# Cross-attention and FFN block on one core: rest keys and values of all batches made in the prologue, later batches scaled on VectorE

## The chip, the cores and the metric

The kernel runs on one core of a Trainium2 chip. The metric is the device time of one execution in microseconds (us). TensorE (PE) multiplies, VectorE (DVE), ScalarE (ACT) and GpSimd (POOL) do the elementwise work, SyncE (SP) issues most DMAs. Each engine works through its own instructions in order, and the engines meet by semaphores.

## What is computed

```python
x = x + xattn(layernorm(x), ctx)            # x: 4 x 1024 x 256, ctx: 4 x 154 x 256
x = x + ffn(layernorm(x))
# xattn: 16 heads of 16; q and k are normalized per head (ln_g, ln_b), q * 0.5
q, k, v = x1 @ Wq.T, ctx @ Wk.T, ctx @ Wv.T
out = softmax(norm(q) @ norm(k).T) @ v;  return out @ Wp.T + bp
# ffn: a token mix with the row before, sigmoid(xr @ W_r.T) * (relu(xk @ W_k.T)**2 @ W_v.T)
```

Everything is float32. Each of the four batches has 154 context rows, so 154 keys and values: 128 fill the partitions once, and 26 are left over. The text calls these 26 the rest.

## The kernel before, in words

The 4096 rows of x are worked in 8 blocks of 512 rows, two blocks to a batch. `rounds` runs `one_round` for t = 0 to 7 on every engine; the order of the work on an engine is the order of the calls written out in that engine's `one_round`. Round t does the attention of block t, finishes the projection and the FFN of block t-1 (`finish`), and prepares the queries of block t+1 (`prepare`). In rounds 1, 3 and 5 the next block begins a new batch b, so these three rounds also prepare the keys and values of that batch. The text calls them the key rounds, and 2, 4 and 6 the plain rounds. A round has four head groups; for each, PE makes scores twice: `score_units` (L436) for the maxima that DVE takes (`maxima`, L1174), and `attend` (L457, L461) for ACT's exponentials (L794), and then `weigh_values` (L471, L474) multiplies with the values.

In a key round the new batch takes these steps:

- SP loads the context (`load_context`, L253) into `cx`, 128 partitions by 2 by 256 columns, of which 154 are keys and the others zeros.
- PE projects keys and values (`keys`, L379): four matmuls of 512 columns, two for rows 0 to 127 into the first bank of `ps_w`, two for the rest into the second. A float32 matmul is two records in the trace.
- ACT copies the keys of both banks to `kf` and their squares to `kt` (`keys_copy`, L741, L742), 512 columns each.
- DVE places the values (`place_values`, L1120, L1122) and so releases the banks; PE's out-projection of the block before (L346 to L348) waits for that.
- DVE sums the squares (L1092), and takes the inverse root for 64 query and 32 key columns together (`guess`, `refine`, `newton`, L1002 to L1021).
- POOL multiplies the keys by it, by the gain and so on (`scale_keys`, L1401 to L1406): five operations over 512 columns, ahead of `with_bias` (L1388) in POOL's order.
- DVE, after the maxima of head group 3, makes `kc_sb` from POOL's products (L1160) and stacks the keys as high and low parts into `ks` and `ksr` (`stack_keys`, L1164, L1165; `key_lows`, L1150, L1152).
- PE transposes them (`keys_transposed`, L414) between the two halves of `ffn_gate` (L337 on `xr`); ACT copies them into the double-buffered `kb` and `kr`.

While that goes on, DVE scales the queries (`queries`, L1099) and mixes the FFN inputs (`mix`, L1215); POOL makes the low part of the FFN activations (`kact_low`, L1413) once ACT has made the high part (L842).

POOL's part of a new batch, and what DVE does with it:

```python
def scale_keys(b, deviations_ready, count):            # POOL, L1392
    pool.wait_ge(deviations_ready, count)
    steps.then(pool.tensor_tensor(kh, kh, deviations, ALU.mult))
    steps.then(pool.tensor_tensor(kh, kh, g, ALU.mult))
    steps.then(pool.tensor_tensor(kh, kh, bb, ALU.add))
    pool.tensor_tensor(kth, kh, bsc, ALU.mult).then_inc(k_products, 1)
    pool.wait_ge(k_products, b)
    pool.tensor_tensor(kh, kh, gsc, ALU.mult).then_inc(k_scaled, 1)
def stack_keys(b):                                     # DVE, L1156
    dve.wait_ge(k_products, b)
    steps.then(dve.tensor_reduce(kc_sb[:, :], kth, AX_X, ALU.add))
    dve.wait_ge(k_scaled, b)
    for j, place, key, const in key_parts():           # 6 parts: 2 casts and a column each
```

The prologue does the same steps for batch 0: `first_keys` (L389), the scaling on DVE (`scale_first_keys`, L1133 to L1138), `first_values` (L398).

Of the kernel before, what the change touches and what calls it, by code (L numbers as in the profile page):

```python
# [71 lines left out]
def xattn_ffn(nc, x, context, weights, aux, out):  # L72
# [3 lines left out]
    with ExitStack() as stack:  # L76
# [35 lines left out]
        kc_sb = sb("kc_sb", [P, 2 * H])  # L112

# [37 lines left out]
        def sems(text):  # L151
# [7 lines left out]
        kp_ready, kf_copied, v_copied, k0_steps, pk_steps, k_products, k_scaled, k_steps, ks_ready = sems(  # L159
            "kp_ready kf_copied v_copied k0_steps pk_steps k_products k_scaled k_steps ks_ready")  # L160
# [9 lines left out]
        wv_in, bp_in, v0_ready = sems("wv_in bp_in v0_ready")  # L170
# [27 lines left out]
        KP_STEPS = 3  # L198
# [14 lines left out]
        def key_parts():  # L213

            kh = kf[:, :, :].rearrange("p a (h d) -> p (a h) d", d=D)
            const = kc_sb[:, :].unsqueeze(2)
            parts = []
            for j in range(2):
                parts.append((j, ks[:, :, j, :], *(ap[:, 0:H].rearrange("p (g j) n -> p g j n", j=2)[:, :, j, :]
                                                   for ap in (kh, const))))  # L220
            for k in range(4):
                parts.append((k % 2, ksr[SLOT * k:SLOT * k + M1], *(
                    ap[0:M1, H:2 * H].rearrange("p (a k) n -> p a k n", k=4)[:, :, k, :] for ap in (kh, const))))
            return parts
# [19 lines left out]
        def _(sp):  # L244
# [58 lines left out]
            sp.wait_ge(cx_in, 16)  # L303
# [14 lines left out]
        def _(pe):  # L318
# [14 lines left out]
            def project_rows(src, weight, hf, done, home=ps_w):  # L333

                for j in (2 * hf, 2 * hf + 1):
                    for kc in range(KC):
                        last = pe.matmul(home[:, hf, C * (j % 2):C * (j % 2) + C], src[:, kc, P * j:P * j + P],  # L337
                                         w[:, kc, weight, :], start=(kc == 0), stop=(kc == KC - 1))
                last.then_inc(done, 1)

            def project_parts(high, low, w_high, w_low, hf, done):

                for j in (2 * hf, 2 * hf + 1):
                    tile, rows_ = ps_w[:, hf, C * (j % 2):C * (j % 2) + C], slice(P * j, P * j + P)
                    for kc in range(KC):
                        pe.matmul(tile, high[:, kc, rows_], w_high[:, kc, :], start=(kc == 0), stop=False)  # L346
                        pe.matmul(tile, high[:, kc, rows_], w_low[:, kc, :], start=False, stop=False)  # L347
                        last = pe.matmul(tile, low[:, kc, rows_], w_high[:, kc, :], start=False, stop=(kc == KC - 1))  # L348
                last.then_inc(done, 1)

            def x1_transposed(t):
                pe.wait_ge(xn1_ready, t + 1)
                for hf in range(2):
                    free(hf)
                    transpose_tiles(xn, hf, x1t_ready)
                    reader[hf] = [(x1t_copied, 2 * t + hf + 1)]

            def queries(t, hf):
                pe.wait_ge(x1t_copied, 2 * (t + 1))
                free(hf)  # L360
                project_rows(x1t, WQ, hf, q_ready)
                reader[hf] = [(q_squared, 2 * t + hf + 1)]

            def q_transposed(t):
                if t == 0:
                    pe.wait_ge(kf_copied, 1)
                for hf in range(2):
                    free(hf)
                    pe.wait_ge(qn_ready, 2 * (t + 1))
                    transpose_tiles(qn, hf, qt_ready)  # L370
                    reader[hf] = [(ql_ready, 2 * t + hf + 1)]

            def keys(b):

                pe.wait_ge(cx_in, 16 * (b + 1))
                for ch in range(2):
                    free(ch)
                    for kc in range(KC):
                        last = pe.matmul(ps_w[:, ch, :], cx[:, kc, P * ch:P * ch + P],  # L379
                                         w[:, kc, WK:WV + 1, :].rearrange("p a b -> p (a b)"),  # L380
                                         start=(kc == 0), stop=(kc == KC - 1))
                    last.then_inc(kp_ready, 1)
                    reader[ch] = [(v_copied, b + 1)]

            def first_keys():
                pe.wait_ge(cx_in, 16)
                for ch in range(2):
                    for kc in range(KC):
# [13 lines left out]
            def keys_transposed(b, first, last):  # L402


                for n in range(first, last + 1):
                    if n in (0, 4):
                        pe.wait_ge(ks_ready, 2 * b + 1 + n // 4)
                    if b > 0:
                        free(n % 2)
                    elif n == 4:  # L410
                        pe.wait_ge(kt_copied, 1)
                    for h in range(4):
                        source = ks[:, 2 * n + h // 2, h % 2, :] if n < 4 else ksr[:, h, :]
                        done = pe.transpose(key_bank(b, n)[0:ROWS, P * h:P * h + P], source, ident)  # L414
                    done.then_inc(kt_ready, 1)
                    if b > 0:
                        reader[n % 2] = [(kt_copied, 5 * b + n + 1)]

            def score_units(t, b, par, gr, first, last):

                m = GROUPS * t + gr
                for u in range(first, last + 1):
                    if u == 0:
                        wait(pe, ct_copied, m)
                        if gr < 2:
                            pe.wait_ge(stacked[gr], stackings(t))
                            if t == 0:
                                pe.wait_ge(stacked_pool[gr], 32)
                        if gr == 0:
                            pe.wait_ge(kt_copied, 5 * (t // 2 + 1))  # L430
                            if t == 0:
                                pe.wait_ge(ones_placed, 32)
                    if u >= 2:
                        pe.wait_ge(b_read, UNITS * m + u - 1)
                    j, g = u // 2, 2 * gr + u % 2
                    pe.matmul(ps_b[:, u % 2, 0:2 * M].rearrange("p (a m) -> p a m", a=2),  # L436
                              xq[0:ROW_MAX, par, g, P * j:P * j + P], kb[0:ROW_MAX, t // 2 % 2, g, :, 0:M],
                              start=True, stop=True).then_inc(b_ready, 1)
# [7 lines left out]
            def attend(t, par, first, last):  # L446


                for n in range(first, last + 1):
                    gr, k = n // 5, n % 5  # L450
                    if k in (0, 2):
                        pe.wait_ge(max_placed[k // 2], 16 * (GROUPS * t + gr + 1))
# [1059 lines left out]
```

## Time and profile before

| | |
|---|---|
| three runs | 491.51, 491.8, 493.22 us (median 491.8) |
| profiled execution | 492.85 us, of which the span from first to last instruction is 491.0 us |
| mean granted TensorE clock | 0.955 of full |
| busy | PE 412.8 us (84%), PE weight loads 267.7, DVE 325.8 (66%), ACT 285.1 (58%), POOL 122.4 (25%) |
| length of round 1 (key) and round 2 (plain), from its first L471 to the next round's | 58.6 and 50.4 us |

Of the views of the profile, the chain of waits is followed back from the last instruction and names what the end waited for at each step; the timeline lists an engine's instructions in order of time, with the idle time before one and who ended it. Busy shares alone say little here, because the engines take turns.

### The profile page before, as it was taken

What the parts mean: (1) busy time and instruction counts of PE and PEld (TensorE: products, weight loads), DVE (VectorE), ACT (ScalarE), POOL (GpSimd) and SP (SyncE); (2) the same over time, 40 slices, a digit from 0 to 9 for tenths busy, and PEclk for the clock granted to TensorE, in tenths of its full rate; (3) what the DMA queues carried; (4) which work ended last, traced back from release to release, by engine and by line L of the source; (5) the groups of instructions that cost most, each with busy time, mean ns of one, the idle gap of its engine ahead of it and who ended that gap; (6) DMA issues with size and microseconds to landing.
All of it is one profiled execution on the core that took longest, in us unless ns stands there. A gap on an engine that the chain in (4) does not pass through costs nothing.

```text
span 491.0 us, 6413 instructions
## 1 busy us (share of the span) xinstructions
PE 412.8 (84%) x2096; PEld 267.7 (55%) x2096; DVE 325.8 (66%) x918; ACT 285.1 (58%) x550; POOL 122.4 (25%) x157
## 2 busy tenths in 40 slices
PE   3377878997789999997889999996899999979856
PEld 2253543465366756574465656573457646646645
DVE  5963384559986685569975785479976775664152
ACT  3535443538585687448574687448483777376452
POOL 5064001004532303214432303215422304111220
PEclk9875896899999999999999999999999999999979
DMA  7150123000501132110501141111401150100011
GB/s 230 41 128 3 45 48 84 14 25 22 129 3 45 45 72 61 57 46 6 125 2 46 44 98 34 58 44 33 101 1 44 46 125 6 45 3 3 1 43 43
DMA packets 17076, 25.18 MB, mean 51 GB/s; under 512 B 2420, under 2 KB 9588, under 8 KB 17044
## 3 DMA queue, kind: packets, MB, share of 16 engines
q1 hardware_dynamic: 14724, 18.75, 15.7%
q0 software_dynamic: 1232, 4.20, 2.6%
q10 hardware_dynamic: 1088, 1.84, 1.1%
q8 instruction: 17, 0.28, 0.3%
q14 instruction: 15, 0.12, 0.1%
HBM read 7.40 MB, written 4.19 MB: 24 GB/s over the span
## 4 chain that ended last, share of the span: by engine, by line
PE 58%; DVE 19%; ACT 16%; DMA 3%; issue 3%; SPq 0%; POOL 0%; DVEq 0%; POOLq 0%; ACTq 0%
PE ps_w L337 8%; PE ps_b L436 8%; PE ps_o L474 6%; PE ps_o L471 5%; ACT e L794 5%; PE ps_a L457 4%; DVE nmax L1174 3%; PE ps_w L346 3%; PE ps_w L511 3%; PE ps_w L330 3%; PE ps_a L461 3%; PE ps_w L348 3%; PE ps_w L347 3%; DVE xr L1215 2%; PE ps_w L379 2%
## 5 line engine op out<-in xcount | busy, mean ns | idle before, releaser
L1174 DVE TENSOR_REDUCE nmax<-ps_b 128x2 f32<-128x308 f32 x256 | 110.2, 472 | 47.4 <-PE ps_b L436 43.7
L436 PE MATMUL ps_b<-kb,xq 98*128 98x308 f32 x256 | 84.0, 390 | 16.8 <-DVE nmax L1174 13.2
L794 ACT ACTIVATE e<-ps_a 128x512 f32<-128x512 f32 x160 | 85.0, 613 | 17.8 <-PE ps_a L461 12.2
L436 PEld LDWEIGHTS ps_b<-kb,xq 98*128 98x128 f32 x256 | 47.7, 199 | 56.6 <-DVE nmax L1174 38.4
L457 PE MATMUL ps_a<-xq,kb 102*128 102x512 f32 x128 | 47.8, 455 | 14.7 <-ACT e L794 9.8
L798 ACT ACTIVATE osb<-ps_o 128x512 f32<-128x512 f32 x32 | 19.2, 599 | 51.9 <-PE ps_o L474 51.9
L1413 POOL TENSOR_TENSOR qh<-xd,ot 128x1024 fp32r<-128x1024 f32 x7 | 16.5, 2360 | 95.9 <-ACT ot L842 76.8
L1368 POOL TENSOR_TENSOR nm<-mv,minus_one 128x4 f32<-128x4 f32 x16 | 3.2, 197 | 148.5 <-DVE mv L1030 148.5
L1190 DVE RECIPROCAL rl<-ps_o 128x16 f32<-128x16 f32 x32 | 8.2, 256 | 47.4 <-PE ps_o L482 47.4
L457 PEld LDWEIGHTS ps_a<-xq,kb 102*128 102x128 f32 x128 | 23.1, 194 | 29.3 <-ACT e L794 19.8
L471 PE MATMUL ps_o<-e,vr 128*128 128x512 f32 x64 | 36.4, 652 | 0.9 <-ACT e L794 0.9
L787 ACT ACTIVATE ct<-ps_b 8x512 f32<-8x512 f32 x32 | 18.8, 588 | 29.9 <-PE ps_b L443 29.9
L474 PE MATMUL ps_o<-e,vm 128*32 128x512 f32 x256 | 36.1, 637 | 0.0
L1420 POOL TENSOR_TENSOR rt<-rt,x 128x512 f32<-128x512 f32 x14 | 17.9, 1278 | 51.9 <-DVE rt L1225 51.9
L511 PE MATMUL ps_w<-xk,w 128*128 128x512 f32 x56 | 26.6, 597 | 3.2 <-DVE ql L1105 3.2
L337 PE MATMUL ps_w<-w,x1t 128*128 128x256 f32 x112 | 27.2, 385 | 0.1
L337 PE MATMUL ps_w<-w,xr 128*128 128x256 f32 x112 | 26.6, 381 | 0.0
L337 PEld LDWEIGHTS ps_w<-w,x1t 128*128 128x128 f32 x112 | 20.7, 189 | 4.7 <-ACT x1t L721 1.9
L443 PEld LDWEIGHTS ps_b<-aux_sb,cs 128*8 128x8 f32 x128 | 8.9, 87 | 25.1 <-DVE cs L1184 14.6
L443 PE MATMUL ps_b<-aux_sb,cs 128*8 128x128 f32 x128 | 20.0, 281 | 2.2 <-DVE cs L1184 2.2
L461 PE MATMUL ps_a<-xq,kr 102*128 102x512 f32 x64 | 21.7, 421 | 0.0
L337 PEld LDWEIGHTS ps_w<-w,xr 128*128 128x128 f32 x112 | 20.2, 190 | 2.4
(212 smaller groups left out, 870.3 us busy)
## 6 DMA issues: line engine op xcount, KB each, us to landing
xq<-qh SPq DMA_DIRECT2D x60, 128.0 KB, 2.4
x_in<-x SPq DMA_DIRECT2D x9, 512.0 KB, 3.5
xq<-ql SPq DMA_DIRECT2D x32, 128.0 KB, 2.4
out<-rt POOLq DMA_DIRECT2D x7, 512.0 KB, 3.4
w<-weights ACTq DMA_DIRECT2D x1, 1024.0 KB, 7.0
xq<-ct SPq DMA_DIRECT2D x64, 8.0 KB
w<-weights ACTq DMA_DIRECT2D x3, 256.0 KB, 5.6
cx<-context SPq DMA_DIRECT2D x4, 154.0 KB, 2.7
```

The lines of the kernel that those rows point to most:

```text
L337: last = pe.matmul(home[:, hf, C * (j % 2):C * (j % 2) + C], src[:, kc, P * j:P * j + P], w[:, kc, weight, :], start=(kc == 0), stop=(kc = ...
L436: pe.matmul(ps_b[:, u % 2, 0:2 * M].rearrange("p (a m) -> p a m", a=2), xq[0:ROW_MAX, par, g, P * j:P * j + P], kb[0:ROW_MAX, t // 2 % 2, ...
L443: last = pe.transpose(ps_b[0:8, 0, P * j:P * j + P], cs[:, j].rearrange("p g q -> p (g q)"), ident)
L457: done = pe.matmul(ps_a[:, n % 3, :], kb[0:ROWS, t // 2 % 2, h // 2, h % 2, 0:M0], xq[0:ROWS, par, h // 2, :], start=True, stop=True)
L461: done = pe.matmul(ps_a[:, n % 3, :], kr[0:ROWS, t // 2 % 2, g, :], xq[0:ROWS, par, g, :], start=(g == 2 * gr), stop=(g == 2 * gr + 1))
L471: pe.matmul(ps_o[:, :], vr[:, t // 2 % 2, gr, :], e[:, (5 * gr + 4) % 10, :], start=True, stop=False, skip_group_check=True)
L474: last = pe.matmul(ps_o[SLOT * k:SLOT * k + SLOT, :], vm[:, t // 2 % 2, 4 * gr + k, :], e[:, (5 * gr + k) % 10, :], start=False, stop=True ...
L511: last = pe.matmul(ps_w[:, hf, :], w[:, kc, FK, P * hf:P * hf + P], xk[:, kc, :], start=(kc == 0), stop=(kc == KC - 1))
L787: nc.scalar.activation(ct[:, :], ps_b[0:8, 0, :], ACT.Copy).then_inc(ct_copied, 1)
L794: nc.scalar.activation(e[:, n % 10, :], ps_a[:, n % 3, :], ACT.Exp).then_inc(e_ready, 1)
L798: nc.scalar.activation(osb[:, :], ps_o[:, :], ACT.Copy).then_inc(o_copied, 1)
L1174: dve.tensor_reduce(nmax[:, u // 2, 2 * (u % 2):2 * (u % 2) + 2], ps_b[:, u % 2, 0:2 * M].rearrange("p (a m) -> p a m", a=2), AX_X, ALU.ma ...
```

## The change

- In the prologue SP also loads the 26 rest rows of batches 1, 2 and 3 into columns of `cx` that were zeros, 32 columns to a batch, with two DMAs of 128 x 3 x 26 elements. The second matmul pair of `first_keys` and of `first_values`, which made batch 0's rest, so makes the rest of all four batches, batch b on partitions 32b to 32b+25; it waits for the two new loads. `kf`, `kt` and `kc_sb` keep the scaled rest keys for the whole run, and ACT copies the rest values to a new tile `v_rest`, after batch 0's first maxima copy.
- The load of batch 0's context no longer waits for the zeroing of `cx`, and the load of block 1 of x waits for the new loads.
- In the key rounds the projection is two matmuls instead of four, the ACT copies have 256 columns instead of 512, the inverse root has 80 columns instead of 96, and the values of the rest come from `v_rest`.
- `scale_keys` leaves POOL. DVE runs it, over 256 columns, right ahead of `stack_keys`.
- All engines' helpers are cut into smaller functions (one unit, one half or one quarter each), called in the same order as before. A few waits that an earlier wait covers are added or dropped with that.

```diff
+        v_rest = sb("v_rest", [P, C])
+        def rest_rows(b):
+            return slice(SLOT * b, SLOT * b + M1)
...
             def load_context(b):
-                wait(sp, kp_ready, 2 * b)
-                sp.dma_start(cx[:, :, 0:M], context[b]).then_inc(cx_in, 16)
+                sp.wait_ge(kp_ready, b + 1)
+                sp.dma_start(cx[:, :, 0:P], context[b][:, :, 0:P]).then_inc(cx_in, 16)
...
             load_x(0, 0)
-            sp.wait_ge(zeroed, 1)
-            load_context(0)
+            sp.dma_start(cx[:, :, 0:M], context[0]).then_inc(cx_in, 16)
...
+            sp.wait_ge(zeroed, 1)
+            for kc in range(KC):
+                sp.dma_start(cx[:, kc, P:2 * P].rearrange("p (b m) -> p b m", m=SLOT)[:, 1:B, 0:M1],
+                             context[1:B, :, kc, P:M].rearrange("b p m -> p b m")).then_inc(rest_in, 16)
...
-            sp.wait_ge(cx_in, 16)
+            sp.wait_ge(rest_in, 32)
             load_x(1, 1)
...
             def keys(b):
                 pe.wait_ge(cx_in, 16 * (b + 1))
-                for ch in range(2):
-                    free(ch)
...
+                free(0)
+                for kc in range(KC):
+                    last = pe.matmul(ps_w[:, 0, :], cx[:, kc, 0:P],
+                                     w[:, kc, WK:WV + 1, :].rearrange("p a b -> p (a b)"),
+                                     start=(kc == 0), stop=(kc == KC - 1))
+                last.then_inc(kp_ready, 1)
+                reader[0] = [(v_copied, b + 1)]
...
             def keys_copy(b):
-                act.wait_ge(kp_ready, 2 * (b + 1))
+                act.wait_ge(kp_ready, b + 2)
+                tiles = slice(0, 2 if b == 0 else 1)
+                nc.scalar.activation(kf[:, tiles, :], ps_w[:, tiles, 0:C], ACT.Copy)
+                nc.scalar.activation(kt[:, tiles, :], ps_w[:, tiles, 0:C], ACT.Square).then_inc(kf_copied, 1)
+            def keep_rest_values():
+                act.wait_ge(v0_ready, 1)
+                nc.scalar.activation(v_rest[:, :], ps_o[:, C:2 * C], ACT.Copy).then_inc(v_rest_copied, 1)
...
-                    main, other = ps_w[:, 0, C:2 * C], ps_w[0:M1, 1, C:2 * C]
+                    main, other = ps_w[:, 0, C:2 * C], v_rest[rest_rows(b), :]
...
-            def scale_first_keys():
+            def scale_keys(b):
+                steps = Steps(dve, key_products, KEY_PRODUCTS * b)
+                n = new_heads(b)
+                keys_, products = kh[:, 0:n], kth[:, 0:n]
...
+                steps.then(dve.tensor_tensor(keys_, keys_, spread(qst[:, 2, QH:QH + n], n), ALU.mult))
+                steps.then(dve.tensor_tensor(keys_, keys_, g, ALU.mult))
+                steps.then(dve.tensor_tensor(keys_, keys_, bb, ALU.add))
+                steps.then(dve.tensor_tensor(products, keys_, bsc, ALU.mult))
+                dve.tensor_tensor(keys_, keys_, gsc, ALU.mult)
+                dve.tensor_reduce(kc_sb[:, 0:n], products, AX_X, ALU.add).then_inc(key_sums, 1)
...
                 split_maxima(m + 2)
                 if new_keys:
+                    scale_keys(b)
                     stack_keys(b)
...
             def one_round(t, b, par, finish, prepare):          # POOL
                 if finish:
                     rstd(1, t - 1, mv2_ready, rs2_ready, p2_steps)
-                if prepare and par == 1:
-                    scale_keys(b, q_steps, Q_STEPS * (t + 2))
                 if prepare:
                     with_bias(t + 1, 1 - par, b + 1)
```

Three places of the order, each of a key round, before and after.

PE, head group 1 of a key round: L379 and L384 are the projection of the new keys and values, L346 and L352 begin the out-projection. Before:

```order
L436 MATMUL ps_b<-kb,xq 128x308 x2
L379 MATMUL ps_w<-w,cx 128x512 x4
L471 MATMUL ps_o<-e,vr 128x512
L474 MATMUL ps_o<-e,vm 32x512 x4
L436 MATMUL ps_b<-kb,xq 128x308 x2
L346 MATMUL ps_w<-wp_high,ot 128x256
```

Now:

```order
L440 MATMUL ps_b<-kb,xq 128x308 x2
L384 MATMUL ps_w<-w,cx 128x512 x2
L475 MATMUL ps_o<-e,vr 128x512
L478 MATMUL ps_o<-e,vm 32x512 x4
L440 MATMUL ps_b<-kb,xq 128x308 x2
L352 MATMUL ps_w<-wp_high,ot 128x256
```

Two of the four projection matmuls are gone, and nothing around them moved.

POOL, key round, between the row statistics (L1371, L1484) and `kact_low` (L1413, L1510). Before:

```order
L1371 TENSOR_TENSOR nb<-nm,rs 128x4
L1401 TENSOR_TENSOR kf<-kf,qst 128x512
L1402 TENSOR_TENSOR kf<-kf,aux_sb 128x512
L1403 TENSOR_TENSOR kf<-kf,aux_sb 128x512
L1404 TENSOR_TENSOR kt<-kf,gs 128x512
L1406 TENSOR_TENSOR kf<-kf,gs 128x512
L1388 TENSOR_TENSOR xb<-x_in,aux_sb 128x1024
L1413 TENSOR_TENSOR qh<-xd,ot 128x1024
```

Now:

```order
L1484 TENSOR_TENSOR nb<-nm,rs 128x4
L1501 TENSOR_TENSOR xb<-x_in,aux_sb 128x1024
L1510 TENSOR_TENSOR qh<-xd,ot 128x1024
```

The five key operations are gone, and `with_bias` (`xb`) follows the row statistics directly.

DVE, key round, after the split of head group 3's maxima (L1184, L1263). Before:

```order
L1184 TENSOR_TENSOR cs<-nmax,cs 128x16
L1160 TENSOR_REDUCE kc_sb<-kt 128x32
L1164 CAST ks<-kf 128x8x16 x2
L1165 CAST ks<-kc_sb 128x8
L1164 CAST ks<-kf 128x8x16 x2
```

Now:

```order
L1263 TENSOR_TENSOR cs<-nmax,cs 128x16
L1214 TENSOR_TENSOR kf<-kf,qst 128x256
L1215 TENSOR_TENSOR kf<-kf,aux_sb 128x256
L1216 TENSOR_TENSOR kf<-kf,aux_sb 128x256
L1217 TENSOR_TENSOR kt<-kf,gs 128x256
L1219 TENSOR_TENSOR kf<-kf,gs 128x256
L1220 TENSOR_REDUCE kc_sb<-kt 128x16
L1243 CAST ks<-kf 128x8x16 x2
L1244 CAST ks<-kc_sb 128x8
```

Five operations of 256 columns now stand on DVE between the maxima and the casts, and the sum behind them has half its columns.

## Rows read from the trace of the kernel before

**Rows 1.** The chain that ended last: its shares of the span by engine.

```profile
PE 58%; DVE 19%; ACT 16%; DMA 3%; issue 3%; SPq 0%; POOL 0%; DVEq 0%; POOLq 0%; ACTq 0%
```

**Rows 2.** The chain through key round 1: start us, us, engine and line.

```profile
96.60 3.45 PE ps_w L379 x8
...
100.08 0.60 ACT kf L741
...
118.83 2.16 DVE qn L1099 x2
...
121.61 2.74 DVE xk L1215 x2
...
126.32 3.81 DVE xr L1215 x2
...
132.53 1.13 PE ps_o L471 x2
```

**Rows 3.** Timeline of key round 1: start, us, instructions, [idle before, who ended it].

```profile
102.62 0.39 PE L346 MATMUL ps_w<-wp_high,ot 128*128 128x256 f32 x1 [0.24 <-DVE vr L1122]
...
133.22 0.68 DVE L1160 TENSOR_REDUCE kc_sb<-kt 128x32 f32<-128x512 f32 x1
...
133.94 0.36 DVE L1164 CAST ks<-kf 128x128 fp32r<-128x128 f32 x2
...
136.16 0.29 DVE L1150 TENSOR_TENSOR ks<-kf,ks 128x128 fp32r<-128x128 f32 x1
...
137.03 2.32 DVE L1150 TENSOR_TENSOR ksr<-kf,ksr 26x64 fp32r<-26x64 f32 x1
...
137.75 1.05 PE L414 MATMUL ps_w<-aux_sb,ks 128*102 128x128 f32 x8 [0.40 <-ACT rt L836]
```

**Rows 4.** Timeline of POOL, key round 1 and plain round 2.

```profile
118.87 1.57 POOL L1401 TENSOR_TENSOR kf<-kf,qst 128x512 f32<-128x512 f32 x1 [6.99 <-DVE qst L1021]
...
126.79 2.79 POOL L1388 TENSOR_TENSOR xb<-x_in,aux_sb 128x1024 f32<-128x1024 f32 x1
136.91 2.36 POOL L1413 TENSOR_TENSOR qh<-xd,ot 128x1024 fp32r<-128x1024 f32 x1 [7.33 <-ACT ot L842]
...
168.49 2.39 POOL L1388 TENSOR_TENSOR xb<-x_in,aux_sb 128x1024 f32<-128x1024 f32 x1
```

**Rows 5.** Timeline of plain round 2, the same places as in round 1.

```profile
170.13 0.69 DVE L1088 TENSOR_REDUCE qst<-ql 128x32 f32<-128x512 f32 x1
...
175.19 1.29 DVE L1099 TENSOR_TENSOR qn<-qn,qst 128x512 f32<-128x512 f32 x2
...
180.68 1.41 DVE L1215 SCALAR_TENSOR_TENSOR xr<-x2t,aux_sb,xr 128x512 f32<-128x512 f32 x2 [0.27 <-ACT xr L818]
...
184.78 1.13 PE L471 MATMUL ps_o<-e,vr 128*128 128x512 f32 x2
...
185.61 0.18 DVE L1184 TENSOR_TENSOR cs<-nmax,cs 128x16 fp32r<-128x16 f32 x1
```

**Rows 6.** Timeline of the prologue and of the first exponentials.

```profile
7.61 3.56 PE L389 MATMUL ps_w<-w,cx 128*128 128x256 f32 x8 [7.61 <-DVE w L1313]
...
15.22 0.69 DVE L1133 TENSOR_TENSOR kf<-kf,qst 128x512 f32<-128x512 f32 x1
...
44.07 2.05 ACT L794 ACTIVATE e<-ps_a 128x512 f32<-128x512 f32 x4
```

**Rows 7.** DMA issues by line: KB each, median us from issue to landing.

```profile
aux_sb<-aux SPq DMA_DIRECT2D x1, 18.0 KB, 5.3
```

**Rows 8.** Busy time by stretch: us; PE, PEld, DVE, ACT, POOL; granted clock; DMA.

```profile
65.00:70.00 5.00, 3.61 (x25) 2.30 (x21) 3.94 (x12) 2.72 (x6) 0.00 (x0) 1.00 0.01 3
75.00:80.00 5.00, 4.71 (x19) 1.08 (x17) 0.46 (x3) 1.19 (x2) 0.00 (x0) 0.59 0.68 146
120.00:125.00 5.00, 2.26 (x12) 1.50 (x12) 4.97 (x7) 4.26 (x9) 4.76 (x4) 1.00 0.15 33
```

More of the change, by code:

```diff
@@ L331, in transpose_tiles, with project_rows @@
                 last.then_inc(done, 1)
[L333 to L338, printed above, removed]
-                last.then_inc(done, 1)
[L341 to L348, printed above, removed]
+            def project_rows(src, weight, j, done, home=ps_w):
+                for kc in range(KC):
+                    last = pe.matmul(home[:, j // 2, C * (j % 2):C * (j % 2) + C], src[:, kc, P * j:P * j + P],
+                                     w[:, kc, weight, :], start=(kc == 0), stop=(kc == KC - 1))
+                last.then_inc(done, 1)
@@ new lines, in project_parts @@
+            def project_parts(high, low, w_high, w_low, j, done):
+                tile, rows_ = ps_w[:, j // 2, C * (j % 2):C * (j % 2) + C], slice(P * j, P * j + P)
+                for kc in range(KC):
+                    pe.matmul(tile, high[:, kc, rows_], w_high[:, kc, :], start=(kc == 0), stop=False)
+                    pe.matmul(tile, high[:, kc, rows_], w_low[:, kc, :], start=False, stop=False)
+                    last = pe.matmul(tile, low[:, kc, rows_], w_high[:, kc, :], start=False, stop=(kc == KC - 1))
@@ L349, in project_parts, with x1_transposed @@
                 last.then_inc(done, 1)
-            def x1_transposed(t):
+            def x1_transposed(t, hf):
                 pe.wait_ge(xn1_ready, t + 1)
-                for hf in range(2):
-                    free(hf)
[L355 to L361, printed above, removed]
+                free(hf)
+                transpose_tiles(xn, hf, x1t_ready)
+                reader[hf] = [(x1t_copied, 2 * t + hf + 1)]
@@ L400, in first_values @@
                 last.then_inc(v0_ready, 1)
[L402 to L417, printed above, removed]
@@ L419, in score_units, with keys_transposed @@
-            def score_units(t, b, par, gr, first, last):
-                m = GROUPS * t + gr
[L422 to L438, printed above, removed]
+            def keys_transposed(b, n):
+                if n in (0, 4):
+                    pe.wait_ge(ks_ready, 2 * b + 1 + n // 4)
+                if b > 0:
+                    free(n % 2)
+                elif n == 4:
+                    pe.wait_ge(kt_copied, 1)
+                for h in range(4):
+                    source = ks[:, 2 * n + h // 2, h % 2, :] if n < 4 else ksr[:, h, :]
+                    done = pe.transpose(key_bank(b, n)[0:ROWS, P * h:P * h + P], source, ident)
+                done.then_inc(kt_ready, 1)
+                if b > 0:
+                    reader[n % 2] = [(kt_copied, 5 * b + n + 1)]
@@ L959, in _ @@
             keys_copy(0)
-            x1_copy(0)
+            for hf in range(2):
+                x1_copy(0, hf)
             for hf in range(2):
@@ L1143, in first_key_lows, with key_lows @@
                 dve.wait_ge(key_highs, 1 + first // 2)
-                key_lows(first, last)
-            def key_lows(first, last):
-                for j, place, key, const in key_parts()[first:last + 1]:
+                key_lows(0, first, last)
+            def key_lows(b, first, last):
+                for j, place, key, const in key_parts(b)[first:last + 1]:
                     high, low = ROW_HI + D * j, ROW_HI2 + D * j
@@ L1338, in _ @@
             assert steps.n == Q_STEPS
-            queries(0)
+            for hf in range(2):
+                queries(0, hf)
             first_key_lows(0, 1)
-            q_low(0)
+            for hf in range(2):
+                q_low(0, hf)
             first_key_lows(2, 5)
@@ L1345, in _ @@
             place_values(0)
-            maxima(0, 0, UNITS - 1)
+            for u in range(UNITS):
+                maximum(0, u)
             split_maxima(0)
```

605 lines of the change are left out of this document (347 added, 258 removed).

## The prediction

> **What bounds the kernel now.** I read first the shares of the chain that ended last [rows 1]: PE holds 58% of it, DVE 19%, ACT 16%, POOL nothing. No engine is the bound throughout; they hand the work to and fro, so a part of the change counts only where the chain passes through it, and POOL can count only by what it does to others. So next I read the chain through one key round, in order of time [rows 2]. The reader is to see three things there that the change touches: the key projection on PE (96.60, 3.45 us), and on DVE the query scaling and the two FFN mixes (2.16, 2.74 and 3.81 us a pair). Then the timeline of a plain round at the same places [rows 5]: there the same pairs take 1.29 and 1.41 us. Between the start of the query scaling and the values of head group 2 (L471) a key round needs 132.53 - 118.83 = 13.70 us [rows 2] and a plain one 184.78 - 175.19 = 9.59 us [rows 5]: 4.1 us more, for the same work on PE, ACT and DVE. What differs is POOL [rows 4]: in the key round it works on the keys from 118.87 on, without a gap until `with_bias` ends at 129.58, and each slow DVE pair lies inside that stretch. In the plain round `with_bias` runs early, beside maxima and a square sum that keeps its 0.69 us [rows 4, 5]. So what slows DVE is a POOL operation beside a DVE operation with two tensors in SBUF, not POOL at work as such.
>
> Last I read when the keys are needed [rows 3]. I count from the start of L471 at 132.53: DVE begins the key sum at +0.7 and the casts at +1.4, the first low part at +3.6 (136.16); the first two parts, which PE waits for, are done by about +4.3. PE starts its transposes at +5.2, released by ACT and not by DVE. So DVE has 0.9 us in hand there.
>
> **The change, part by part**, for one of the three key rounds.
>
> *Projection.* Eight records in 3.45 us become four: 1.72 us less on the chain [rows 2]. PE then waited another 0.24 us for the values to be placed [rows 3]. Now PE reaches the out-projection at about 102.38 - 1.72 = 100.66. From the end of the projection (98.32), copies and placing at their old length (100.08 to 102.58) [rows 2, 3] would end at 100.8, and two of the ACT copies have half the columns, so the wait goes or stays, 1.72 to 1.97. I take **-1.9**.
>
> *POOL's key operations.* They go, and `with_bias` moves up behind the row statistics, as in plain rounds, where it costs DVE nothing [rows 4, 5]. DVE's three pairs lose 0.87 + 1.33 + 2.40 = 4.6 us if xk falls to 1.41 as xr does [rows 2, 5]; the whole stretch shrinks to a plain round's by 4.1, since PE and ACT then end it. I take **-4.1**. The ten root operations on 80 columns instead of 96 give about -0.1.
>
> *DVE's new work.* No row shows a 256-column operation of this form. One of 512 columns takes 0.69 [rows 6], one of 128 takes 0.29 [rows 3]; the line between gives 0.42, with about 0.04 of waiting 0.46. Five and half a sum come to 4 x 0.46 + 0.4 + 0.4 = 2.6 us, in place of the 0.72 from 133.22 to 133.94 [rows 3]: +1.9. In a plain round the split before it stands 0.2 us later against L471 (185.61 [rows 5]: +0.83). So casts begin at about +3.5, low parts at +5.7, and the first two parts are done at +6.4, if nothing disturbs them: 1.2 us after PE wants them.
>
> *What they now meet.* POOL's `kact_low` runs from +4.4 to +6.8 (136.91, 2.36 us) [rows 4], waiting on ACT, which the change leaves where it is against L471. Before, only a rest low part met it, which took 2.32 instead of some 0.2 us [rows 3], in the shadow of the transposes. Now casts and low parts are on DVE then. The low parts are the same form and must wait; that alone makes PE's delay 2.1 us (done at +7.3). For the casts no row shows a meeting: from below they pay nothing, like the square sum [rows 5], from above they are held whole, like the low part. I take the upper end: their tensors are those of the low part, in SBUF on both sides. With 1.3 us of casts left at +4.4, DVE goes on at +6.8, casts until +8.1, low parts until +8.7: **+3.5** for PE (1.2 to 3.5). The transposes and copies behind keep their length, and the later stacking of the rest stays inside them.
>
> The Trainium skill, page "SBUF — State Buffer", section "Who interferes with whom", has the rule: VectorE and GpSimd share one pair of SBUF ports as an exclusive lock, for VectorE operations with two SBUF inputs and for casts in the mode that uses both ports; the first to start keeps it for the whole instruction. For the pairs and the low part the trace agrees (3.81 against 1.41, 2.32 against 0.2); for casts no row here shows it. By that rule the casts are held, which is the +3.5, while by the square sum's row it would be +2.1. The rule speaks against this change in the one place where it puts new VectorE work beside `kact_low`.
>
> *Prologue, once.* The ACT copy of the rest values stands right before the first exponentials, where ACT is busy without a gap until they start at 44.07 [rows 6]: about +0.3 (half of a 512-column copy of 0.60 [rows 2]). Two loads with short rows go ahead of the second half of the first projection. The nearest row is the small load, 5.3 us to landing [rows 7]; issued by about 4 us they land near 9.4, when PE begins that half (half of 3.56 after 7.61 [rows 6]). Price 0 to 1.5; I take +0.4. All other changed waits and the smaller loads lie where engines idle; SP's queue is moved back by two issues of half a microsecond, long before the first queries.
>
> *Sum.* (-1.9 - 4.1 - 0.1 + 3.5) x 3 = -7.8, plus 0.7: **-7.1 us** on the profiled execution's 492.85, so 485.7. That execution is 1.05 above the median of the three runs (491.8), against which I forecast 484.7.
>
> **The rivals.**
>
> *A. The late keys cost less.* Casts run free: +2.1, so -4.0 a round, -12 + 0.7, 480.5. Or `kact_low` doesn't fall on them: +1.2, -4.9 a round, 477.8. For it: no row shows a cast held, and POOL has to get in between back-to-back DVE operations. Against: it got in between the mixes at each step.
>
> *B. The idle PE loses its clock: slower.* While PE waits for the keys it idles from about +4.8 to +8.7. In round 0 PE was busy 3.61 of 5 us, and then ran at 0.59 of the full clock on average, so mostly at 1.2 GHz [rows 8]: 4.71 us busy lost 4.71 x 0.41 = 1.9 us per 5 us. One such stretch in each key round makes -2.6 + 1.9 = -0.7, with the prologue 490.4; two make -2.6 + 3.8 = +1.2, so 491.8 + 3.6 + 0.7 = 496. It decides at an extra of 2.4 us a round, some 6 us of PE work at the lower clock. Against: in key round 1 PE was busy only 2.26 of 5 us and kept its full clock (1.00) [rows 8], and DVE's freed time makes the stretch before denser.
>
> *C. The change doesn't speed DVE up.* If the excess of 4.1 us is not POOL's doing, only the projection is won and the late keys are lost: (-1.9 + 3.5) x 3 + 0.7 = +5.5, 497. Against: the DVE pairs are slow exactly while POOL works, and the plain round's are not [rows 2, 4, 5].
>
> *D. The prologue slips*, by rest loads that land late: +1.5 and a later everything, 486.
>
> **How the numbers follow.** Forecast 0.45 with D's 0.07 beside it; A 0.30; B 0.14 (half of it with one stretch, within 0.5%, a quarter with two, a quarter with less, still faster); C 0.04. Forecast, D and A are faster by over 0.5% (under 489.3; 0.5% is about what a measurement here can tell from no change). Faster: 0.45 + 0.07 + 0.30 + 0.03 = 0.85, less a little for terms that miss together: 0.83. Same 0.09, slower 0.08. The range takes in A's ends below and a part of B above: 477 to 490. The forecast's own range, from the terms 1.7 to 2.0, 4.1 to 4.6, 2.9 to 4 and 0.3 to 1.9, is 481 to 488.
>
> **What would show it.** L384 has half the records and 1.7 us of the chain. The pairs of query scaling and mixes are down to 1.3 to 1.4 us in rounds 1, 3 and 5, and `xb` follows the row statistics. On DVE five operations of about 0.42 us stand after the third split. PE's transposes of `ks` are now released by DVE's low parts instead of ACT's tanh, some 3.5 us later against L471, and one cast or low part shows the length of a `kact_low`. Wrong would be: casts of 0.22 us beside `kact_low`; transposes still released by ACT; a granted clock under 0.9 in the slices of the key rounds; mixes that stay above 2 us.

## The result and the profile after

| | before | after |
|---|---|---|
| median of ten runs | 493.7 us (490.68 to 495.25) | 488.0 us (484.72 to 490.34) |
| profiled execution, and its span | 492.85, 491.0 us | 489.34, 487.5 us |
| mean granted clock of it | 0.955 | 0.937 |

The ratio is 0.9883, 95% interval 0.9853 to 0.9912: faster by 5.7 us, where 7.1 were forecast. (The ten runs of before hold the three with a median of 491.8 against which the forecast was made.) One execution of E4 below (488.37 us, granted clock 0.933) fell in a slower state, so the median given for E4 is that of its other five.

The page of the kernel after, two of its lines: the granted clock in 40 slices, and the chain's shares by engine, which answer to [rows 1].

```profile
PEclk9875896699989999999989999999899999999979
...
PE 62%; ACT 17%; DVE 15%; issue 3%; DMA 2%; SPq 0%; POOL 0%; POOLq 0%; DVEq 0%; ACTq 0%
```

DVE has gone from 19% of the chain to 15%. In the clock line slices 12, 21 and 29 (counted from 1, 12.2 us each) have an 8 where before had a 9: they begin at 134, 244 and 341 us, where the keys are made in the three key rounds. A granted clock under 0.9 in the slices of the key rounds is what the prediction named as a sign of being wrong. Slice 8, in round 0, has a 6 for an 8. The clock is where the explanation will end.

The chain through key round 1 has the projection that answers to [rows 2]: half the records, half the time.

```profile
97.96 1.72 PE ps_w L384 x4
```

DVE in key round 1, the timeline from the query scaling to the first low part [rows 2, 3]:

```profile
117.84 1.29 DVE L1181 TENSOR_TENSOR qn<-qn,qst 128x512 f32<-128x512 f32 x2
...
119.67 1.40 DVE L1292 SCALAR_TENSOR_TENSOR xk<-x2t,aux_sb,xk 128x512 f32<-128x512 f32 x2
...
123.13 1.41 DVE L1292 SCALAR_TENSOR_TENSOR xr<-x2t,aux_sb,xr 128x512 f32<-128x512 f32 x2
...
128.16 0.42 DVE L1214 TENSOR_TENSOR kf<-kf,qst 128x256 f32<-128x256 f32 x1
...
130.34 0.41 DVE L1220 TENSOR_REDUCE kc_sb<-kt 128x16 f32<-128x256 f32 x1
130.78 0.36 DVE L1243 CAST ks<-kf 128x128 fp32r<-128x128 f32 x2
...
131.58 2.44 DVE L1243 CAST ksr<-kf 26x64 fp32r<-26x64 f32 x2
...
135.27 0.29 DVE L1232 TENSOR_TENSOR ks<-kf,ks 128x128 fp32r<-128x128 f32 x1
```

The three pairs are back at 1.3 to 1.4 us. Behind the split the new products take 0.42 each, and one pair of rest casts takes 2.44 us where its neighbours take 0.29. POOL shows why [rows 4]: `xb` now runs early, and `kact_low` lies over the slow casts.

```profile
111.03 2.38 POOL L1501 TENSOR_TENSOR xb<-x_in,aux_sb 128x1024 f32<-128x1024 f32 x1
131.62 2.36 POOL L1510 TENSOR_TENSOR qh<-xd,ot 128x1024 fp32r<-128x1024 f32 x1 [18.21 <-ACT ot L891]
```

PE, same place, with the start of head group 2's weighing (L475) from which the prediction counts, called the anchor below:

```profile
127.23 1.12 PE L475 MATMUL ps_o<-e,vr 128*128 128x512 f32 x2
...
135.99 1.08 PE L419 MATMUL ps_w<-aux_sb,ks 128*102 128x128 f32 x8 [3.94 <-DVE ks L1234]
137.38 1.95 PE L419 MATMUL ps_w<-aux_sb,ks 128*102 128x128 f32 x8 [0.31 <-ACT kb L815]
139.26 1.07 PE L419 MATMUL ps_w<-aux_sb,ksr 128*102 128x128 f32 x4
140.12 2.18 PE L344 MATMUL ps_w<-w,xr 128*128 128x256 f32 x8
```

The key transposes begin 135.99 - 127.23 = 8.76 us after the anchor, released by DVE (before: 5.22, by ACT [rows 3]). And the second eight take 1.95 us where the first eight took 1.08: the same work, slower, behind an idle 3.94 us. The windows say what it is (us; PE, PEld, DVE, ACT, POOL busy; granted clock; DMA):

```profile
132.00:136.00 4.00, 0.06 (x2) 0.01 (x1) 3.89 (x16) 0.31 (x1) 1.97 (x1) 1.00 0.01 5
136.00:140.00 4.00, 3.69 (x20) 3.00 (x20) 3.76 (x19) 2.28 (x4) 0.00 (x0) 0.65 0.00 0
350.00:354.00 4.00, 4.00 (x19) 3.08 (x18) 3.29 (x17) 2.39 (x4) 0.39 (x3) 0.50 0.00 0
```

The clock is 1.00 while PE idles, and 0.65 over the four microseconds in which it works again. At the same place of key round 5 it is 0.50, the whole stretch at the lower of the two levels, 1.2 GHz.

**Where the time went, by legs.** A leg is the time from the start of one head group's weighing by the rest values (L471 before, L475 after) to the next one's, on PE's timeline; a key round has four. In us:

| leg of the key rounds 1, 3, 5 | before | after | change |
|---|---|---|---|
| 3 of the round before to 0 (holds the projection) | 12.97, 12.73, 12.73 | 12.31, 11.07, 11.09 | -0.66, -1.66, -1.64 |
| 0 to 1 | 15.49, 15.33, 15.33 | 15.02, 14.93, 14.95 | -0.4 |
| 1 to 2 (the DVE pairs) | 17.16 each | 12.70 each | -4.46 |
| 2 to 3 (the keys) | 15.23, 15.46, 15.20 | 19.84, 19.76, 20.87 | +4.61, +4.30, +5.67 |

So the key rounds win 4.46 us in one leg and lose 4.3 to 5.7 in the next. Nearly all that is left of the gain is the projection.

### The profile page after: what moved, and what is told of

Read it like the earlier page. It is cut to its first block, busy times and chain, and to the rows that moved or that the text cites. A ratio compares the mean times of both kernels' runs of the same rounds, so it can differ in the third digit from the quotient of the medians.

```text
span 487.5 us, 6404 instructions
## 1 busy us (share of the span) xinstructions
PE 412.4 (85%) x2084; PEld 270.9 (56%) x2084; DVE 316.5 (65%) x933; ACT 282.7 (58%) x551; POOL 98.0 (20%) x142
## 3 DMA queue, kind: packets, MB, share of 16 engines
q1 hardware_dynamic: 15524, 18.75, 15.8%
## 4 chain that ended last, share of the span: by engine, by line
PE 62%; ACT 17%; DVE 15%; issue 3%; DMA 2%; SPq 0%; POOL 0%; POOLq 0%; DVEq 0%; ACTq 0%
PE ps_b L440 8%; PE ps_w L344 7%; PE ps_o L478 6%; PE ps_o L475 6%; PE ps_w L515 5%; ACT e L849 5%; PE ps_a L460 4%; PE ps_w L338 3%; PE ps_w L352 3%; PE ps_a L464 3%; PE ps_w L354 3%; PE ps_w L353 3%; PE ps_w L419 3%; DVE nmax L1253 3%; DVE ksr L1243 2%
## 5 line engine op out<-in xcount | busy, mean ns | idle before, releaser
L460 PE MATMUL ps_a<-xq,kb 102*128 102x512 f32 x128 | 47.8, 456 | 14.4 <-ACT e L849 9.0
L1510 POOL TENSOR_TENSOR qh<-xd,ot 128x1024 fp32r<-128x1024 f32 x7 | 16.5, 2360 | 128.2 <-ACT ot L891 109.2
L475 PE MATMUL ps_o<-e,vr 128*128 128x512 f32 x64 | 36.4, 652 | 0.3 <-ACT e L849 0.3
L344 PE MATMUL ps_w<-w,xr 128*128 128x256 f32 x112 | 27.7, 392 | 0.0
```

The lines of the kernel that those rows point to most:

```text
L344: last = pe.matmul(home[:, j // 2, C * (j % 2):C * (j % 2) + C], src[:, kc, P * j:P * j + P], w[:, kc, weight, :], start=(kc == 0), stop=( ...
L460: done = pe.matmul(ps_a[:, n % 3, :], kb[0:ROWS, t // 2 % 2, h // 2, h % 2, 0:M0], xq[0:ROWS, par, h // 2, :], start=True, stop=True)
L475: pe.matmul(ps_o[:, :], vr[:, t // 2 % 2, gr, :], e[:, (5 * gr + 4) % 10, :], start=True, stop=False, skip_group_check=True)
```

## The experiments

They ask two things. What makes the keys late: DVE's new work as such, or `kact_low` on top of it? And does the idle time really cost the clock behind it, or is that a coincidence? My theory was the held cast and the idle time; the rival of each is that it hides behind another wait. Runs keep the numbers of their labels; legs are in us for key rounds 1, 3 and 5.

| run | edit | leg 1 to 2 | leg 2 to 3 | median | ratio to before, 95% |
|---|---|---|---|---|---|
| before | | 17.16 | 15.23, 15.46, 15.20 | 493.7 | 1 |
| after | | 12.70 | 19.84, 19.76, 20.87 | 488.0 | 0.9883 (0.9853 to 0.9912) |
| E1 | subtraction later | 12.7 | 16.59, 16.62, 17.68 | 478.6 | 0.9687 (0.9651 to 0.9723) |
| E6 | long fill | 12.7 | 20.64, 20.65, 20.64 | 490.6 | 0.9939 (0.9906 to 0.9973) |
| E10 | short fill | 12.7 | 18.75, 18.75, 18.79 | 484.2 | 0.9789 (0.9747 to 0.9832) |
| E4 | products on GpSimd | 15.00, 14.80, 14.81 | 15.32, 16.82, 16.83 | 483.4 | 0.9776 (0.9737 to 0.9816) |
| E5 | before, products on VectorE | 12.86 | 20.78, 21.13, 21.60 | 498.6 | 1.0071 (1.0032 to 1.0109) |
| E7 | 128 rows first | 12.7 | 18.51, 17.49, 18.38 | 482.0 | 0.9764 (0.9725 to 0.9802) |
| E8 | gate first | 12.7 | 20.23, 20.41, 20.28 | 489.0 | 0.9896 (0.9857 to 0.9935) |
| E9 | E1 and E7 | 12.7 | 15.31, 15.33, 15.36 | 472.6 | 0.9579 (0.9527 to 0.9630) |

**E1, the subtraction later.**

```diff
                 if finish:
+                    if prepare and par == 1:
+                        pool.wait_ge(ks_ready, 2 * b + 2)
                     kact_low(t - 1, t + 1 if prepare else t)
```

> The changed kernel, with GpSimd's subtraction for the FFN's low part (kact_low) in the key rounds put behind the last low part of the keys. Legs are counted from the start of one head group's weighing by the rest values to the next one's; in the changed kernel the leg from head group 2 to 3 of the key rounds took 19.84, 19.76 and 20.87 us (before 15.23, 15.46 and 15.20), and the key transposes began 8.76 us after group 2's weighing (before 5.22). Theory (the prediction's own): 2.15 us of the wait is the one cast that GpSimd's subtraction holds (2.44 instead of 0.29 a pair); then the transposes begin at about 6.6, PE's wait of 3.94 falls to about 1.8, the leg falls by 2.15 to some 17.7 us, and by up to one more if the shorter idle time also keeps the clock: 479 to 482 us, ratio to the kernel before 0.970 to 0.976. The subtraction then ends near 10 after the anchor and the FFN's values start only at 17 to 18, so nothing waits for it. Rival (the vector work itself is what the transposes wait for, the held cast hides behind another wait): begin stays at 8.4 to 8.8, time 487 to 488, ratio 0.988.

The theory holds: the transposes begin where it put them, and the time, 478.6 us, is just under the 479 to 482 expected. From the timelines of E1, the rest casts on DVE, PE's transposes, and POOL's subtraction:

```profile
131.40 0.28 DVE L1243 CAST ksr<-kf 26x64 fp32r<-26x64 f32 x2
...
133.65 1.08 PE L419 MATMUL ps_w<-aux_sb,ks 128*102 128x128 f32 x8 [1.78 <-DVE ks L1234]
135.04 1.13 PE L419 MATMUL ps_w<-aux_sb,ks 128*102 128x128 f32 x8 [0.31 <-ACT kb L815]
...
135.21 2.38 POOL L1510 TENSOR_TENSOR qh<-xd,ot 128x1024 fp32r<-128x1024 f32 x1 [21.98 <-DVE ksr L1234]
```

The cast is back to 0.28, the transposes begin at 133.65 - 127.05 = 6.60 after the anchor (expected 6.6), and the second eight take 1.13. The leg lost 3.2 us, of which 2.16 is the earlier start; the other 1.1 is the clock that stayed. In round 5 the second eight took 1.95 here too, behind a wait of 1.82: the leg is 1.1 longer there.

**E6 and E10, TensorE's wait filled.** In E10 `n` runs to 8 instead of 14.

```diff
                 values_transposed(t, 2)
                 if prepare and par == 1:
+                    for n in range(14):
+                        pe.matmul(ps_b[:, 1, 0:C], xr[:, n % 2, 0:P], w[:, n % 2, FR, :], start=True, stop=True)
                     keys_transposed(b, 0)
```

> The changed kernel, with 14 more matmuls of 256 columns (about 3.3 us, into a PSUM bank that nothing reads then) put on TensorE ahead of the key transposes of each key round, so that it works while it waits for the keys. Theory (the idle 3.9 us before the transposes is what lowers the granted clock behind it): the transposes begin where they did (8.76 after group 2's weighing), but eight of them take 1.07 us instead of 1.95 and more, the clock of the stretch behind the wait is 1.00 instead of 0.50 to 0.72, and the leg from group 2 to 3 falls to about 18.7 us (15.2 of before and 3.5 of late keys) in all three key rounds: minus 3 to 4 us, 484 to 485 us, ratio 0.980 to 0.982. Rival (the clock falls there for another reason): legs and clock stay as they are, ratio 0.988 or more.

> The changed kernel with a shorter fill of TensorE's wait: 8 more matmuls (3.55 us by the 6.21 that 14 took in the longer fill, which ran on 1.9 us past the time at which the keys were ready). Their result isn't read. Theory (the idle time lowers the clock): the fill ends at about 8.3 us after group 2's weighing, the transposes begin at 8.7 to 8.8 as in the change, run at full clock (1.07 for eight, where the change has 1.95), and the leg from group 2 to 3 is 18.6 to 18.9 us in all three key rounds where the change has 19.84, 19.76 and 20.87. 483 to 486 us, ratio 0.979 to 0.985. Rival: the legs stay at 19.8 to 20.9.

PE in E6, its prologue and key round 1:

```profile
11.22 2.07 PE L395 MATMUL ps_w<-w,cx 128*128 128x256 f32 x4 [1.55 <-DMA cx<-context]
...
134.63 6.21 PE L675 MATMUL ps_b<-w,xr 128*128 128x256 f32 x28
140.68 1.04 PE L419 MATMUL ps_w<-aux_sb,ks 128*102 128x128 f32 x8
142.03 1.13 PE L419 MATMUL ps_w<-aux_sb,ks 128*102 128x128 f32 x8 [0.31 <-ACT kb L817]
```

I had sized the fill at 3.3 us; 14 matmuls take 6.21 and end 1.9 us after the keys are ready, so the time of E6 proves nothing. (In its profiled execution the rest loads also landed late: PE waited 1.55 us for them, rival D, and the first weighing began 3.0 us later than in the change.) What E6 does show is the clock: the transposes are at full speed. The short fill isolates it. PE in E10, key round 1, from the fill on:

```profile
128.56 3.62 PE L675 MATMUL ps_b<-w,xr 128*128 128x256 f32 x16
132.68 1.08 PE L419 MATMUL ps_w<-aux_sb,ks 128*102 128x128 f32 x8 [0.49 <-DVE ks L1236]
134.07 1.13 PE L419 MATMUL ps_w<-aux_sb,ks 128*102 128x128 f32 x8 [0.31 <-ACT kb L817]
...
135.95 1.94 PE L344 MATMUL ps_w<-w,xr 128*128 128x256 f32 x8
```

The keys are as late as in the change (132.68 - 123.91 = 8.77 us after the anchor), and work that nobody reads makes the kernel faster: legs of 18.75 in all three rounds, 1.1, 1.0 and 2.1 us shorter, and 484.2 us. So the idle 3.9 us costs the clock behind it; the price is 4.2 us over the three rounds.

**E4, one part undone: the products on GpSimd again.** Its `scale_keys` is that of the kernel before, at its old place and over 256 columns; DVE's `stack_keys` waits for it and forms the sum.

```diff
                 if new_keys:
-                    scale_keys(b)
                     stack_keys(b)
...
+                if prepare and par == 1:
+                    scale_keys(b, q_steps, Q_STEPS * (t + 2))
                 if prepare:
                     with_bias(t + 1, 1 - par, b + 1)
```

> The changed kernel, with one part undone: the five products that scale the keys are on GpSimd again, at their old place, with 256 columns in place of the 512 of before. Theory (GpSimd's products hold VectorE's pairs of 512 columns for as long as they run, and the late keys are the price of moving them): GpSimd is busy about 4.0 us with the products and 2.4 to 2.8 with the bias behind them, 6.6 of the 10.7 before, so of the 4.46 us by which the leg from group 1 to 2 had fallen about 2.75 come back (15.4 us); the leg from 2 to 3 falls to 14.9 (before 15.2 less a reduction of half the width). Net minus 2.5 a key round: 480 to 482 us, ratio 0.972 to 0.977, faster than the change as made. Rival (taking the products off GpSimd is what pays): the leg from 1 to 2 goes back to 17.2 and the clock is not the price, 488 or more, ratio 0.988 to 0.995.

E4, key round 3: POOL's first product and its bias, DVE's `qn` and `xr`, and PE at the anchor:

```profile
222.29 1.13 POOL L1515 TENSOR_TENSOR kf<-kf,qst 128x256 f32<-128x256 f32 x1 [6.79 <-DVE qst L1098]
...
227.77 2.37 POOL L1503 TENSOR_TENSOR xb<-x_in,aux_sb 128x1024 f32<-128x1024 f32 x1
...
222.25 1.72 DVE L1181 TENSOR_TENSOR qn<-qn,qst 128x512 f32<-128x512 f32 x2
...
228.30 3.04 DVE L1295 SCALAR_TENSOR_TENSOR xr<-x2t,aux_sb,xr 128x512 f32<-128x512 f32 x2
...
233.74 1.89 PE L475 MATMUL ps_o<-e,vr 128*128 128x512 f32 x2 [0.18 <-ACT e L849]
```

The leg 1 to 2 gave back 2.1 to 2.3 us, near the 2.75 expected. The leg 2 to 3 was 14.9 by the theory and came out at 15.32 once and at 16.8 twice: there the weighing ran at the lower clock (1.89 us against 1.12). What lowered it isn't shown: PE's longest idle time in the leg ahead was 1.03 us in round 3, while the kernel before kept its clock behind 1.62 at the same place (PE's wait for `qn` in round 1). So 483.4, above the 480 to 482 expected, but the direction stands: in the change as it was made, the move of the products to VectorE is a loss of 4 to 5 us against leaving them, halved, on GpSimd.

**E5, one part alone: the kernel before with its products on VectorE.** Its `scale_first_keys` is called from `stack_keys`, over all 512 columns, and POOL's `scale_keys` goes.

> The kernel before, with one part of the change alone: the five products on VectorE at the place where the changed kernel has them, still over 512 columns, with the projection of 154 rows and 512 columns of keys left. Theory (the move to VectorE and the halving only pay together): the leg from group 1 to 2 falls by some 4.1 us to 13.0; the products cost 5 x 0.70 = 3.5 us on VectorE and GpSimd's subtraction then also holds a cast, about 2, so the leg from 2 to 3 grows by 5.5 and by one to two more through the clock: plus 2 a key round, 494 to 499 us, ratio 1.000 to 1.014. Rival (the contention was nearly all of the gain): minus 1.5 a key round, ratio 0.988 to 0.993.

Slower, as the theory had it. DVE's first casts and PE's transposes, key round 1 of E5:

```profile
130.18 1.79 DVE L1163 CAST ks<-kf 128x128 fp32r<-128x128 f32 x2
...
134.56 3.79 PE L414 MATMUL ps_w<-aux_sb,ks 128*102 128x128 f32 x16 [4.71 <-DVE ks L1152]
```

4.3 us are won in one leg and 5.6 to 6.4 lost in the next. This time `kact_low` holds a cast of the 128 rows, and the wait is 4.71 us. So the contention is real and worth 4.3 to 4.5 us a key round (E5, and the change itself), but the move costs as much or more where its work lands: over 512 columns (E5), and by E4 over 256 too, as long as `kact_low` stands where it does.

**E7, the 128 rows first.**

```diff
-                for j, place, key, const in key_parts(b):
...
-                last.then_inc(keys_high, 1)
-                dve.wait_ge(keys_high, b)
-                key_lows(b, 0, 1)
-                key_lows(b, 2, 5)
+                for n, (first, end) in enumerate(((0, 1), (2, 5))):
+                    for j, place, key, const in key_parts(b)[first:end + 1]:
...
+                    last.then_inc(keys_high, 1)
+                    dve.wait_ge(keys_high, 2 * b - 1 + n)
+                    key_lows(b, first, end)
```

> The changed kernel, with the key chain on VectorE written in another order: casts and low parts of the 128 rows first, then casts and low parts of the 26 rest rows; GpSimd's subtraction stays where the change has it, so it still holds a rest cast. Theory (only what stands ahead of the first four key transposes is on the path): the rest casts and the hold, 3.7 us in all, leave the path, the transposes begin about 5.0 us after group 2's weighing in place of 8.76, PE's wait of 3.94 falls to under 0.3, the clock behind it stays at 1.00, and the fifth transpose waits for the rest's low parts until about 8.9, which is near where the fourth ends. Leg from group 2 to 3: 15.3 to 16 us (19.8 to 20.9 in the change as made, 16.6 with the subtraction later). 473 to 477 us, ratio 0.960 to 0.967. Rival (the fifth transpose, which needs the rest keys, is as late as before, so that the wait only moves behind the fourth): leg 17.5 to 18.5, 481 to 484 us.

A miss by 5 us, on the mechanism. The time, 482.0, is the one that the rival gave, but the wait didn't move behind the fourth transpose as the rival has it. DVE and PE in E7, key round 1, and PE in key round 3:

```profile
127.80 2.31 DVE L1234 TENSOR_TENSOR ks<-kc_sb,ks 128x8 fp32r<-128x8 f32 x1
...
130.45 1.08 PE L419 MATMUL ps_w<-aux_sb,ks 128*102 128x128 f32 x8 [2.42 <-DVE ks L1234]
131.85 1.64 PE L419 MATMUL ps_w<-aux_sb,ks 128*102 128x128 f32 x8 [0.31 <-ACT kb L815]
...
235.92 1.08 PE L419 MATMUL ps_w<-aux_sb,ks 128*102 128x128 f32 x8 [2.41 <-DVE ks L1234]
237.31 1.13 PE L419 MATMUL ps_w<-aux_sb,ks 128*102 128x128 f32 x8 [0.31 <-ACT kb L815]
```

The hold did not stay with the rest rows. `kact_low` starts 4.4 us behind the anchor in the change, in E5 and here, and what DVE had there paid each time: a rest cast, a cast of the 128 rows, and now a low part of the first 128 rows, 8 columns wide, 2.31 us in place of 0.17. PE still waited 2.4 us in all three rounds. The clock fell behind it in rounds 1 and 5 and stayed in round 3, where the leg is 17.49: with the clock kept it is still 2.2 us above that of before.

**E8, useful work in the wait.** The second half of the FFN gate goes ahead of `keys_transposed` on PE, and `ffn_tanh(t - 1, 1)` ahead of `keys_stacked` on ACT.

> The changed kernel, with the second half of the FFN gate's matmuls ahead of the key transposes on TensorE (and its tanh ahead of the copies of the keys on ScalarE): the keys are as late as in the change, but useful work fills half of the wait. Theory: the transposes still begin 8.7 us after group 2's weighing, the wait falls from 3.94 to about 2.2, the 1.8 us of gate matmuls are off the path, and the clock, with an idle time as short as the 1.78 of the run with the later subtraction, stays at 1.00: leg 16.7 to 17.5 us (minus 2.5 to 3.5 a key round), 478 to 482 us, ratio 0.969 to 0.976. Rival (the tanh that now stands ahead of the key copies, or the bank that both use, makes the transposes wait in their turn): leg over 18, ratio over 0.98.

The time is the rival's (legs over 20, ratio over 0.98), its cause is not. ACT's tanh (L885) and PE in E8, key round 1:

```profile
129.70 0.60 ACT L885 ACTIVATE rt<-ps_w 128x512 f32<-128x512 f32 x1 [1.51 <-PE ps_w L344]
...
131.88 3.61 PE L419 MATMUL ps_w<-aux_sb,ks 128*102 128x128 f32 x16 [2.21 <-DVE ks L1234]
...
137.25 0.52 PE L440 MATMUL ps_b<-kb,xq 98*128 98x308 f32 x2 [1.17 <-ACT kr L823]
```

The tanh is over (130.30) before the transposes begin, and they wait for DVE as in the change. The wait fell to 2.21 as expected, but the sixteen records of the transposes take 3.61 us, at the lower clock for the most part. And the gate had been covering the copies of the last keys on ACT: without it the score units wait 1.17 us for `kr`, in all three rounds. In round 3 the transposes ran at full clock (1.08 and 1.13 us for eight), and the clock fell only behind that second wait; its leg is the longest of the three. The leg is 0.4 and 0.65 us longer than in the change in two rounds and 0.6 shorter in the third.

**E9, both orders.** The edits of E1 and E7 together.

> The changed kernel with both the rows' order of the seventh run (128 rows first) and GpSimd's subtraction behind the last low part. Theory: the rest casts aren't held either, the fifth transpose finds its rows ready at about 7.2, and the leg from group 2 to 3 is at its floor, PE's own work: 14.8 to 15.3 us. 471 to 475 us, ratio 0.956 to 0.963, the fastest of all. Rival (with the first wait gone the two orders don't add, the score units behind wait for the copies of the keys on ScalarE): the same as the seventh run within 1 us.

PE in E9, key round 1:

```profile
128.21 1.05 PE L419 MATMUL ps_w<-aux_sb,ks 128*102 128x128 f32 x8 [0.40 <-ACT rt L885]
129.57 1.13 PE L419 MATMUL ps_w<-aux_sb,ks 128*102 128x128 f32 x8 [0.31 <-ACT kb L815]
131.15 0.64 PE L419 MATMUL ps_w<-aux_sb,ksr 128*102 128x128 f32 x4 [0.45 <-DVE ksr L1234]
```

The transposes begin 5.22 us after the anchor, released by ACT, exactly as in the kernel before [rows 3]; the rest's low parts cost 0.45. The leg is 15.3, that of before, while leg 1 to 2 keeps its 4.46 us. At 472.6 us it beats both kernels: 21.1 us under the one before, 15.4 under the change as made. The two orders add because each removes a different part of the wait: E1 the hold, E7 the rest casts ahead of the first low parts. And here, by the legs, the move to VectorE pays: legs 1 to 2 and 2 to 3 take 28.0 us together, against 15.00 + 15.32 = 30.3 in E4's best round.

## Why the prediction was right, and where it was off

*Projection, -1.9.* Right: the two legs that hold it lost 1.64 to 1.66 and 0.38 to 0.47 us, together 2.0 to 2.1 in rounds 3 and 5, with the -0.1 of the root operations in them.

*POOL's key operations, -4.1.* Right, slightly more: -4.46 in each key round, and E5 shows 4.3 from this edit alone. Rival C is dead.

*DVE's new work and what it meets, +3.5.* Right in each part: products of 0.42, casts from +3.55, a cast held for the length of `kact_low`, transposes from +8.76 against +8.7 foretold. Rival A is dead with it. With the clock kept (E10) the leg is 18.76 on average against 15.30 before: +3.47. The Trainium skill, page "SBUF — State Buffer", section "Who interferes with whom", counts casts among the VectorE operations that GpSimd can shut out; that was the open point, and the trace agrees (2.44 us against 0.28 with the subtraction out of the way). The square sum's row [rows 5], which would have made it +2.1, did not carry over to casts.

*Prologue, +0.7.* Not seen, and small: the first weighing began at 47.55 against 47.54. The copy of the rest values takes its 0.36 us on ACT, but the first score units, which wait for a load of queries, began 0.25 us earlier than before (33.88 against 34.13), which made up for it; whether that is the change's doing or luck isn't shown. The rest loads landed in time, except in E6's profiled execution.

*The step that failed* is the sentence "The transposes and copies behind keep their length". They don't: PE's idle 3.9 us costs the clock behind it. I had this as rival B, with a price of 1.9 us a stretch, and set it against the forecast as another case with a chance of 0.14. It was no other case but a part of the same one: wherever the forecast's late keys come true, the idle time is there and so is its price, 1.0 to 2.1 us in each round, 4.2 in all (after against E10). My evidence against it was a stretch with PE busy 2.26 of 5 us that kept its clock [rows 8]; the longest idle time in it was 1.62 us, whereas here PE did 0.06 us of work in 4. The Trainium skill, page "TensorE: Matmul & The Clock Gate", section "HAM oscillation — how this bites in real kernels", has the pattern of a wait in each turn of a loop after which the array starts slow; the trace agrees in that the work behind the wait is slow, 1.95 us for eight records of the transposes against 1.13 with the wait filled, but in round 1 the first eight still took 1.08.

*The size, 5.7 us against 7.1,* came out as near as it did partly by luck. With the wait filled (E10) the change gains 9.5 us (484.2 against 493.7), more than was forecast: about 3.0 us a key round by the legs of rounds 3 and 5, where the sum had 2.6, and the prologue's 0.7 didn't come. These made up for part of the clock's 4.2 us.

*In the profiled execution* the gain was 3.5 us, not 5.7. Round 0's clock came back later there, 0.86 from 90 to 100 us where before had 1.00, which took 1 to 1.3 us. I don't count this against the change: from the first weighing to that of round 1 the profiled executions took 51.8 to 52.3 us (before, after, E1, E4, E6) or 47.8 to 49.5 (E5, E7 to E10), though the edits of the experiments don't touch that stretch. E6, E7 and E8 lost another 2.4 to 2.5 us to the clock in round 7, where their instructions are those of the change. What sets this stays open, and it is why legs and not spans are compared above.

## What to carry to other kernels

Before moving work from one engine to another to end a contention, look at what the other engine's next operation meets at the new place: the contention went along, from the mixes to the key casts, and only moving the other party (E1) ended it. Order a chain by who waits for which part, then give the engine that contends a wait, if its result is needed late. Price a wait on TensorE as its length plus, where the clock may fall, the work behind it at the lower clock, and put that into the forecast itself, not beside it.

## What the hardware showed that was not expected

- Filling TensorE's wait with matmuls that nobody reads makes the kernel faster: 484.2 against 488.0 us (E10).
- The length of the wait alone doesn't tell whether the clock falls: at the same place of the same program it stayed behind an idle 1.78 us (E1, round 1) and fell behind 1.82 (E1, round 5), and it fell behind 2.42 (E7, rounds 1 and 5) and stayed behind 2.41 (E7, round 3). In round 7, where E7 and E9 do the same, it fell behind a wait of 1.31 us for a DMA in E7 (0.50 from 420 to 424 us) and stayed at 1.00 behind the same 1.31 us in E9. What decides it stays open.
- The length of an operation that meets GpSimd's has little to do with its own size: 8 columns (E7), 64 of 26 rows (after) and 128 (E5) paid what was left of GpSimd's 2.34 to 2.48 us.
- The five products on GpSimd took 0.73 to 1.22 us each beside VectorE over 256 columns (E4) and 1.27 to 1.61 over 512 (before); from the first product to the bias behind them that is 5.0 to 5.5 us against 7.9, so half the columns was well over half the time.
